# Stacks of the expert attention turned by transposing DMAs, and a ternary MLP with its weights made earlier and an f16 output product

## The edit

The two stacks get a slot for each parity of the sequence and are turned by two transposing DMAs on the sync queue; TensorE's turns and the two copies go. The turned stacks are laid out tile by tile. In stage D each gelu is taken twice, into f32 and into f16, a lower half is subtracted by VectorE or GpSimd, and the output product is made of two f16 products; the sums and the ternary weights are made in the routed stage; x is read from SBUF without a load; the sync queue stores.

```diff
 # expert attention
-    qsT = c.sb("b_qsT", [P, 2, G, N], F16)
-    ksT = c.sb("b_ksT", [P, 2, G, N], F16)
+    qsT = c.sb("b_qsT", [P, 2, TT, G, P], F16)
+    ksT = c.sb("b_ksT", [P, 2, TT, G, P], F16)
...
+            def turn_stacks(b, p):
+                sp.wait_ge(lo_ready, 2 * b + 2)
+                if b > 1:
+                    sp.wait_ge(st_ready, (b - 1) * G * HH)
+                for src, dst, ready in ((qs, qsT, qsT_ready), (ks, ksT, ksT_ready)):
+                    sp.dma_start_transpose(dst[:, p, :, :, :].rearrange("p t g q -> p (t g) q"),
+                                           src[:, p, :, :, :].rearrange("p t h c -> p (t h c)")).then_inc(ready, 16)
...
 # PE, group loop
-                    if g == 1 and next1:
-                        turn_stack(b + 1, 1 - p, qs)
...
-                    if g == 1 and next1:
-                        turn_stack(b + 1, 1 - p, ks)
...
 # PE, start
-            turn_stack(0, 0, qs)
-            turn_stack(0, 0, ks)
-            scores(0, 0, 0)
+            pe.wait_ge(lo_ready, 2)
             turn_x(1, 1)
             qkv(1, 0)
+            scores(0, 0, 0)
...
 # ACT and DVE, group loop
-                    if g == 1 and next1:
-                        q_rows(b + 1, 1 - p)
...
-                    if g == 1 and next1:
-                        k_rows(b + 1, 1 - p)
...
 # routed stage, DVE
+            for j in range(2):
+                last = nc.vector.tensor_reduce(total[:, j:j + 1], w[f"D_W{j + 1}"][:, :], AX_X, ALU.add,
+                                               apply_absolute_value=True)
+            last.then_inc(total_ready, 1)
...
             weights(1)
+            ternary()
             lower(0)
...
 # stage D, PE outputs
-                        nc.tensor.matmul(ps_out[p][:, t, :], h[:, p, j, t * P:(t + 1) * P], wt2[:, j * P:(j + 1) * P],
-                                         start=(j == 0), stop=False)
-                    last = nc.tensor.matmul(ps_out[p][:, t, :], ones_row[:, :], w["D_b2"][:, :],
-                                            start=False, stop=True)
+                        cols = wt2[:, j * P:(j + 1) * P]
+                        nc.tensor.matmul(ps_out[p][:, t, :], hh[:, p, j, s], cols, start=(j == 0), stop=False)
+                        nc.tensor.matmul(ps_out[p][:, t, :], hl[:, p, j, s], cols, start=False, stop=False)
+                    nc.tensor.matmul(ps_out[p][:, t, :], ones_h[:, :], b2h[:, :], start=False, stop=False)
+                    last = nc.tensor.matmul(ps_out[p][:, t, :], ones_h[:, :], b2l[:, :], start=False, stop=True)
...
 # stage D, ACT gelu
-                    nc.scalar.activation(h[:, p, j, :], ps_h[j][:, :], ACT.Gelu, bias=w["D_b1"][:, j:j + 1])\
+                    nc.scalar.activation(hf[:, p, j, :], ps_h[j][:, :], ACT.Gelu, bias=w["D_b1"][:, j:j + 1])
+                    nc.scalar.activation(hh[:, p, j, :], ps_h[j][:, :], ACT.Gelu, bias=w["D_b1"][:, j:j + 1])\
                         .then_inc(h_ready, 1)
...
 # stage D, DVE (GpSimd takes j = 0 and 2 in the same way)
+            x_lo(1)
+            low(0)
+            for i in range(TURNS):
+                if i + 1 < TURNS:
+                    low(i + 1)
+                if i + 2 < TURNS:
+                    x_lo(i + 2)
+                finish(i)
```

More of the change, by code:

```diff
@@ L625, in load @@
                 sp.dma_start(x_in[:, p, :, :], x_all[:, ds(b * TT, TT), :]).then_inc(x_in_ready[p], 16)
+            def turn_stacks(b, p):
[5 more added lines that the diff above has]
+                                           src[:, p, :, :, :].rearrange("p t h c -> p (t h c)")).then_inc(ready, 16)
             load(2, 0)
             load(3, 1)
-            with sp.Fori(1, B // 2 - 1) as i:
-                for p in range(2):
-                    b = 2 * i + p
+            sp.wait_ge(slots_set, 14)
+            turn_stacks(0, 0)
+            for b in range(B - 1):
+                if 2 <= b < B - 2:
                     sp.wait_ge(x_turned, b + 1)
-                    load(b + 2, p)
+                    load(b + 2, b % 2)
+                turn_stacks(b + 1, (b + 1) % 2)
         @block.gpsimd
@@ L738, in qkv @@
                 nc.tensor.matmul(a, xTl[:, s], w["B_wh"][:, :], start=False, stop=True).then_inc(qkv_made, 1)
[L740 to L751, removed]
             def turn_back(b, t):
@@ L778, in scores @@
                         r0 = CH * hh
-                        last = nc.tensor.matmul(ps_sc[:, hh, c0:c1], qsT[r0:r0 + CH, p, g, t * P:(t + 1) * P],
-                                                ksT[r0:r0 + CH, p, g, 0:c1 - c0], start=False, stop=True,
+                        last = nc.tensor.matmul(ps_sc[:, hh, c0:c1].rearrange("p (s q) -> p s q", q=P), qsT[r0:r0 + CH, p, t, g, :],
+                                                ksT[r0:r0 + CH, p, 0:t + 1, g, :], start=False, stop=True,
                                                 skip_group_check=True)
@@ L894, in qkv_hi @@
                 act.wait_ge(qkv_made, 2 * b + t + 1)
+                if t == 0 and not (isinstance(b, int) and b < 2):
+                    act.wait_ge(qsT_ready, 16 * (b - 1))
+                    act.wait_ge(ksT_ready, 16 * (b - 1))
                 src = ps_side[:, 0:SC].rearrange("p (j h f) -> p j h f", j=3, f=F)
                 pair = [P, G * HH, 2, F]
-                nc.scalar.mul(qs[:, t, :, 0:2 * F].rearrange("p h (j f) -> p h j f", f=F),
+                nc.scalar.mul(qs[:, p, t, :, 0:2 * F].rearrange("p h (j f) -> p h j f", f=F),
                               src[:, 0, :, :].unsqueeze(2).broadcast_to(pair), 1.0 / 512)
-                nc.scalar.mul(ks[:, t, :, 0:CH].rearrange("p h (j f) -> p h j f", f=F)[:, :, 0:3:2, :],
+                nc.scalar.mul(ks[:, p, t, :, 0:CH].rearrange("p h (j f) -> p h j f", f=F)[:, :, 0:3:2, :],
                               src[:, 1, :, :].unsqueeze(2).broadcast_to(pair), 1.0 / 64)
@@ L982, in add_max @@
                 dve.wait_ge(max_turned, n + 1)
-                nc.vector.tensor_tensor(qmT[:, g % 2, :], ps_mx, qsT[:, p, g, :], ALU.add).then_inc(qmT_ready, 1)
+                nc.vector.tensor_tensor(qmT[:, g % 2, :].rearrange("p (t q) -> p t q", q=P),
+                                        ps_mx.rearrange("p (t q) -> p t q", q=P), qsT[:, p, :, g, :], ALU.add).then_inc(qmT_ready, 1)
             def divide(b, t):
@@ L1037, in _ @@
             x_lo(0)
-            qkv_lo(0, 0)
-            qkv_lo(0, 1)
-            k_rows(0, 0)
+            qkv_lo(0, 0, 0)
+            qkv_lo(0, 0, 1)
             dve.wait_ge(slots_set, 14)
+            x_lo(1)
+            qkv_lo(1, 1, 0)
             row_max(0, 0)
-            x_lo(1)
-            qkv_lo(1, 0)
             each_batch(dve, batch)
@@ L1183, in stage_b_routed @@
     eight = c.sb("m_eight", [2 * E * C, P], F16)
+    ones = c.sb("m_ones", [P, P])
+    total = c.sb("m_total", [P, 2])
+    scale = c.sb("m_scale", [P, 2])
+    rscale = c.sb("m_rscale", [P, 2])
+    tern = c.sb("m_tern", [P, BANK])
     xT = c.sb("m_xT", [P, PB, 2, 2 * P], F16)
@@ L1215, in stage_b_routed @@
     xy_step = c.sem("m_xy_step")
+    total_ready = c.sem("m_total_ready")
+    sum_ready = c.sem("m_sum_ready")
     def pair_of(u):
@@ L1434, in _ @@
                 count(s)
+            pe.wait_ge(total_ready, 1)
+            pe.wait_ge(consts_set, B2_ZERO)
+            nc.tensor.matmul(ps_row[:, COL:COL + 2], ones[:, :], total[:, :], start=True, stop=True)\
+              .then_inc(sum_ready, 1)
             blocks = w["hl"][:, :, :, :].rearrange("p n l d -> p (n l d)")
@@ L1629, in finish_step, with ternary @@
                     fin_normalise(nc, dve, fin, x_all, g, 1, 0, Q)
+            def ternary():
+                dve.wait_ge(sum_ready, 1)
+                nc.vector.tensor_scalar(scale[:, :], ps_row[:, COL:COL + 2], 1.0 / (4 * D * D), 1e-8, ALU.mult, ALU.max)
+                dve.drain()
+                nc.vector.reciprocal(rscale[:, :], scale[:, :])
+                dve.drain()
+                for j in range(2):
+                    src = w[f"D_W{j + 1}"][:, :]
+                    nc.vector.tensor_scalar(tern[:, :], src, rscale[:, j:j + 1], None, ALU.mult)
+                    dve.drain()
+                    nc.vector.tensor_scalar(tern[:, :], tern[:, :], MAGIC, None, ALU.add)
+                    dve.drain()
+                    nc.vector.tensor_scalar(tern[:, :], tern[:, :], -MAGIC, None, ALU.add)
+                    dve.drain()
+                    nc.vector.tensor_scalar(tern[:, :], tern[:, :], -1.0, 1.0, ALU.max, ALU.min)
+                    dve.drain()
+                    nc.vector.tensor_tensor(tern[:, :], tern[:, :], src, ALU.subtract)
+                    dve.drain()
+                    nc.vector.tensor_tensor(w[f"D_t{j + 1}"][:, :], src, tern[:, :], ALU.add).then_inc(w["D_made"], 1)
+                    dve.drain()
+            dve.wait_ge(w["D_ready"], W_D)
             for q in range(QS):
@@ L2174, in stage_d @@
     C = 4
-    MAGIC = 1.5 * 2.0 ** 23
```

(187 more changed lines are left out.)

45 lines of the change are left out of this document (18 added, 27 removed).

## The computation

```python
# L0_ffn: attention per sequence, 16 heads of 8, causal, then a mixture of experts
wei = jnp.einsum('bhtf,bhsf->bhts', q, k) * d ** (-0.5)
wei = jax.nn.softmax(jnp.where(mask, wei, -jnp.inf), axis=-1)
attn = jnp.einsum('bhts,bhsf->bhtf', wei, v)
...
# L1_ffn
def _ternary(w):
    scale = jnp.maximum(jnp.mean(jnp.abs(w)), 1e-08)
    w_t = jnp.clip(jnp.round(w / scale), -1.0, 1.0)
    return w + jax.lax.stop_gradient(w_t - w)
h = jax.nn.gelu(jnp.einsum('bsd,fd->bsf', x, _ternary(W1)) + b1, approximate=False)
out = jnp.einsum('bsf,df->bsd', h, _ternary(W2)) + b2
```

## Baseline

| what | us |
|---|---|
| median of 3 runs | 1536.38 |
| profiled execution: its time | 1535.41 |
| profiled execution: span | 1533.8 |
| expert attention, 403 to 421: PE, DVE, ACT, POOL busy of 18.0 | 15.11, 12.42, 10.95, 8.30 |
| its scores L779, first and last start | 354.8, 641.6 |
| copy of the turned q stack L908, each | 1.01 |
| copy of the turned k stack L970, each | 0.69 |
| routed stage, VectorE idle before its first m_hl L1607 | 31.46 |
| stage D, gelu L2323 x32, busy in all | 19.8 |
| stage D, output product L2285 x256, busy in all | 36.4 |
| last 79 us (1455 to 1534): PE, DVE, ACT, POOL busy | 67.33, 36.07, 24.49, 14.55 |

### Profiler output for the unedited kernel

How to read it: one execution, slowest core, us unless ns; L and a number is a source line. 1 busy time by engine, 2 the same in 40 slices (tenths; PEclk the granted TensorE clock), 3 DMA queues, 4 the chain that set the end, 5 groups by cost and what they waited for, 6 DMA issues and landing times. The chain is left out here.

```text
span 1533.8 us, 37744 instructions
## 1 busy us (share of the span) xinstructions
PE 1253.1 (82%) x13051; PEld 881.4 (57%) x13051; DVE 1072.5 (70%) x2788; ACT 846.7 (55%) x1794; POOL 826.2 (54%) x1000
## 2 busy tenths in 40 slices
PE   6999999967888888750899876788888899898597
PEld 4777777753444444350566554556666667666465
DVE  4888888854666666652344775988898988887444
ACT  6777777724655565530222226766666777776132
POOL 1334444343444444457852632897887877777312
PEclk9999999986999999855899998999998999999699
DMA  6344444233000000001322320121223112312211
GB/s 193 63 90 89 89 89 89 55 60 141 8 7 7 7 7 3 1 3 51 90 76 74 91 56 15 36 46 33 46 38 71 32 33 41 54 31 45 54 49 35
DMA packets 188814, 80.44 MB, mean 52 GB/s; under 512 B 159507, under 2 KB 180756, under 8 KB 188694
## 3 DMA queue, kind: packets, MB, share of 16 engines
q1 hardware_dynamic: 180662, 56.94, 17.7%
q0 software_dynamic: 6464, 16.79, 3.9%
q10 hardware_dynamic: 1568, 5.11, 0.9%
HBM read 18.38 MB, written 16.52 MB: 23 GB/s over the span
## 5 line engine op out<-in xcount | busy, mean ns | idle before, releaser
L1802 POOL TENSOR_SCALAR_AFFINE_SELECT c_sc<-c_sc 128x1024 f16<-128x1024 f16 x128 | 159.1, 1243 | 94.2 <-DVE c_sc L2074 93.3
L217 POOL TENSOR_TENSOR a_onhl<-a_on,a_onhl 128x384 f16<-128x384 f32 (+1 forms) x96 | 90.2, 944 | 207.1 <-ACT a_onhl L392 207.0
L2074 DVE SCALAR_TENSOR_TENSOR c_sc<-c_ps_sc,c_sc 128x384 f16<-128x384 f32 x256 | 130.1, 549 | 44.4 <-ACT c_sc L2008 43.8
L915 ACT ACTIVATE b_probs<-b_ps_st 128x384 f32<-128x384 f32 x256 | 112.1, 492 | 57.4 <-PE b_ps_st L800 53.8
L1479 ACT ACTIVATE m_hh<-m_ps_h 128x512 f16<-128x512 f32 x78 | 46.6, 597 | 166.2 <-PE m_ps_h L1390 164.7
L1912 PE MATMUL c_ps_sc<-c_qT,c_kT 64*128 64x256 f32 x512 | 96.2, 448 | 49.5 <-DVE c_sc L2074 48.9
L2008 ACT ACTIVATE c_sc<-c_ps_sc 128x384 f16<-128x384 f32 x256 | 112.4, 497 | 36.1 <-PE c_ps_sc L1914 35.9
L975 DVE TENSOR_REDUCE b_negmax<-b_ps_sc 128x4 f16<-128x512 f32 (+1 forms) x128 | 116.7, 956 | 12.5 <-PE b_ps_sc L779 12.5
L1607 DVE SCALAR_TENSOR_TENSOR m_hl<-m_ps_h,m_hh 128x512 f16<-128x512 f32 x78 | 53.8, 689 | 100.8 <-ACT m_hh L1479 100.8
L1785 POOL TENSOR_TENSOR c_oghl<-c_og,c_oghl 128x256 f16<-128x256 f32 x128 | 109.2, 853 | 1.0 <-ACT c_oghl L2016 1.0
L1929 PE MATMUL c_ps_att<-c_vh,c_sc 128*128 128x65 f16 x1536 | 95.1, 197 | 17.9 <-POOL c_sc L1802 17.9
(11 more groups left out here) (316 smaller groups left out, 4439.4 us busy)
## 6 DMA issues: line engine op xcount, KB each, us to landing
moe_rows<-b_zeros ACTq DMA_DIRECT2D x2, 2496.0 KB, 11.8
moe_out<-fin_tiles SPq DMA_DIRECT2D x78, 64.0 KB
a_piece<-in_L_ffn_W_dram POOLq DMA_DIRECT2D x8, 512.0 KB, 5.9
a_x_in<-in_L_attn_x_dram SPq DMA_DIRECT2D x16, 128.0 KB, 5.4
out_dram<-d_final POOLq DMA_DIRECT2D x8, 256.0 KB, 2.7
b_x_in<-x_all SPq DMA_DIRECT2D x14, 128.0 KB, 2.0
c_x_in<-x_all SPq DMA_DIRECT2D x14, 128.0 KB, 2.8
a_piece<-in_L_attn_w_qkv_dram POOLq DMA_DIRECT2D x3, 512.0 KB, 5.6
```

What stands on the lines that cost most here:

```text
L217: nc.gpsimd.tensor_tensor(onhl[:, p, t, 1, m0 * P:m1 * P], on[:, n % 2, 0:(m1 - m0) * P], onhl[:, p, t, 0, m0 * P:m1 * P], ALU.subtract).t ...
L915: nc.scalar.activation(probs[:, g % 2, hh, :], ps_st[hh % 2][:, 0:SC], ACT.Exp, scale=EXP_SCALE)\
L1802: nc.gpsimd.affine_select(out=diag, in_=diag, compare_op=ALU.is_ge, fill=0.0, base=0, pattern=[[0, 4], [0, 2], [1, P]], channel_multiplier ...
L2074: nc.vector.scalar_tensor_tensor(sc[:, (h // 2) % 2, 1, h % 2, :], ps_sc[h % 2][:, 0:SC], SCALE, sc[:, (h // 2) % 2, 0, h % 2, :], ALU.mul ...
```

## On the chip

New time over old: 0.9857, so faster.

The changed kernel takes 1512.85 us (median of 4 runs, 1510.95 to 1516.3) against 1535.7 us before (4 runs, 1531.32 to 1537.82): ratio 0.9857, 95% interval 0.9828 to 0.9886, so 22.85 us less. The profiled executions span 1512.2 and 1533.8 us, 21.6 us apart. The time went as follows; a point in time is the start of the last (or first) instruction of its kind in the trace.

The account below looks back on a forecast made before the run. The prediction took the serial loop between row maxima to pace the attention and the f32 output product to bound the last stage's turns. Savings of 15 us net and 12 us made 27 us: 1509 us, range 1496 to 1522.

Parts of the forecast that it names:

- The attention: Expert attention: one interval between row maxima shortens by 1.15 us in 15 batches, 17 us; about 2 us lost at start.
- The forecast interval of 3.35 us: Expert attention: first of four intervals between row maxima falls from 4.5 to about 3.35 us without turning and copies.
- The DMAs stay off the path: Expert attention: a pair of transposing DMAs takes 5 to 6 us, hidden except about 2 us once at the start.
- the forecast 10: Expert attention: transposing DMAs have about 10 us from the lower halves to the scores that need them.
- The way to a slower kernel that was feared: Expert attention: DMA pair takes 13 us, each batch waits 3 us, adding 45 us, near 1554 us; chance slower 0.03.
- The ternary weights made earlier: Last stage's start: making the ternary weights moves into the routed stage, where the vector engine has 31 us idle.
- given back, as forecast: Last stage: doubled first gelus and the longer drain give back much of the start's saving; no separate size given.
- The last stage (D, the ternary MLP): Last stage, ending the kernel: earlier ternary weights and shorter turns, less what is given back, save 12 us.
- near 7.2 us a turn: Last stage: each turn falls from 8.08 us, with eight gelus of 0.62 us and about 2.2 us of loop.
- the forecast's loop: Last stage: gelu, lower half, x_lo, first hidden product add about 2.2 us to ScalarE's eight gelus each turn.

## Review

### Why the prediction held in the sum and missed in one term

The forecast was 1509 us, between 1496 and 1522; measured were 1512.85 us.

**The main cause of the outcome.** The changed kernel is 22.85 us faster (1512.85 against 1535.7) mostly because the expert attention no longer turns its stacks on TensorE nor copies them out of PSUM: with that part of the change alone the kernel took 1518.65 us against 1535.42. The time lay in the loop that paces this stage, row maxima to row maxima: in the one head group of four that held the turning, the interval was 4.50 us and became 3.2 us. Put back one after another, TensorE's 16 transposes made it 3.86 us and ScalarE's 1.01 us copy with its waits, ahead of the group's exponentials, 4.50 us; VectorE's 0.69 us copy added nothing to it. With all three back the kernel took 1538.32 us. Of this interval TensorE's time and ScalarE's copy have about equal shares, 0.68 and 0.64 us. The distance from first to last scores tells them apart less well, because the granted clock changed with each step: the transposes added 2.6 us to it at a clock that rose from 0.92 to 0.98, ScalarE's copy 14.1 us at one that fell to 0.96; at the full clock the copy cost 0.66 us a sequence, some 10 us.

**The attention, forecast 17 us less and 2 us more at the start: right in mechanism, near in size.** The time from the first to the last row maxima fell by 17.6 us, and the start cost 0.4 us. The forecast interval of 3.35 us was 3.2 us. What the forecast did not have is TensorE's clock. A sequence at the full granted clock went from 17.94 to 16.41 us, 1.5 us less, but most sequences after the change took 17.1 to 17.5 us. From 385 to 609 us the granted clock was 0.96 before and 0.91 to 0.92 in the four kernels with the changed attention (the changed kernel, the one with the attention part alone and two that change only the last stage); in the three with TensorE's transposes put back it was 0.98, 0.96 and 0.95, though the transposing DMAs run in these too. Over the 15.75 sequences between the first and the last scores the changed kernel took 269.2 us, 17.1 each, 10.8 us more than at 16.41; the kernel before took 286.9 us, 18.2 each, 4.4 us more than at 17.94. Within one kernel the price can be read from its sequences. The changed kernel's from 393.79 to 410.22, at a granted clock of 1.00, and from 427.51 to 444.84, at 0.90 (the same views for the kernel before are 17.94 us at 1.00 and 19.30 us at 0.91):

```profile
393.79:410.22 16.43, 13.64 (x168) 6.38 (x168) 11.82 (x30) 9.97 (x25) 8.43 (x15) 1.00 0.20 42
427.51:444.84 17.33, 15.00 (x168) 6.83 (x168) 11.81 (x29) 9.97 (x25) 8.33 (x15) 0.90 0.18 38
```

The number of instructions is the same but for one, VectorE, ScalarE and GpSimd are as busy, and TensorE's busy time is 1.36 us longer. Only two of the changed kernel's fifteen sequences ran at the full clock, eight of the kernel before, so most of the 6 us between the two went to the clock; that is read from the traces, and no run changed the clock alone. Why the clock is lower without the transposes stays open.

**The DMAs stay off the path: right.** The forecast was 5 to 6 us for a pair. Each lands in 3.2 us, and k is issued 1.3 us behind q, so the pair takes 4.5 us. The time there is turned out nearer to 8 us than to the forecast 10: the pair issued from 400.90 is for scores that start at 408.8. Beside the zeroing stores at the start the k stack took 7.6 us, issued at 366.6 for scores at 375.3. The way to a slower kernel that was feared, a wait in every sequence, did not occur.

**The ternary weights made earlier: right.** In the routed stage they were made from 690.1 to 697.7, in the time when VectorE waits for the first hidden product (720.35). With that the first residual of stage D starts 18.9 us behind stage C's last rows, against 21.7 us before. Most of the 10 us that the making took was given back, as forecast: ScalarE now makes sixteen gelus for the first two turns, from 1440.83 to 1450.2, and VectorE's first residual, at 1451.44, stands in its program behind the second turn's lower halves, though the first output product had ended at 1449.6.

**The last stage (D, the ternary MLP), forecast 12 us less: the size of one term was wrong.** It gave 5.3 us: 2.9 us at its start, 0.7 us in the seven turns between the first residual and the last, 1.7 us behind the last residual, where the sync queue's store lands in 2.3 us (the GpSimd queue's took 2.7 us, and 0.78 us for its issue). The failed step is "near 7.2 us a turn": it stayed at 8.10 us. The forecast took ScalarE's eight gelus (5.0 us) and 2.2 us that hang on them for the bound, and its sum had no term for VectorE's own work in a turn, the normalising above all. That took 1.11 us before and takes 2.88 us now, because GpSimd subtracts two lower halves in the same time (1.16 us each, the first started 0.06 us ahead of it). With GpSimd's two subtractions left out the normalising took 1.12 us and a turn 6.82 us, and that turn was the forecast's loop, 4.6 us of gelus and 2.2 us behind them; with the two moved to VectorE the normalising took 1.12 us and most turns 7.60 us. The f16 output product did take TensorE off the path (31.73 of 45 us busy from 1455 to 1500, against 42.65), and the turn became VectorE's, not ScalarE's. That the sum came within 4 us of the measured time is in part luck, as two misses have opposite signs: 12 us were forecast for this stage against 5.3, and 15 us for the attention with its start against 17.2.

The Trainium skill, SBUF — State Buffer, section "Who interferes with whom", says that a VectorE `tensor_scalar` in a mode that takes both port pairs and a GpSimd instruction hold the shared pair one at a time, each for its whole length, and that the one that starts first makes the other wait. The trace agrees that one waits for nearly the whole of the other: single instructions of the normalising reach 1280 ns against a median of 341 ns, 0.94 us longer, most of one GpSimd subtraction, and the group of four ends at 1465.78, after GpSimd's two have ended at 1465.19. On the order it agrees for the first pair only; GpSimd's second subtraction is shown to start 0.03 us after VectorE's second instruction (1464.03 and 1464.00), and it is VectorE's that took 1.27 us. In which mode VectorE's instructions ran, no run here shows.

### What to carry to other kernels

Find the loop that paces a stage and look at its intervals one by one: a 1.01 us copy on ScalarE ahead of the loop's exponentials, with its waits, made the interval 0.64 us longer, though ScalarE is busy only 61% of the time. When an engine's work is shared with another, look at what the second one runs at the same moment: halving VectorE's subtractions by GpSimd here made VectorE's turn 0.5 us longer (8.10 against 7.60 us), not 1.3 us shorter. And read a stage's gain together with the granted clock of both traces: a gain of 1.5 us a sequence at the full clock came out as 1.1 us.

### What the runs showed of the hardware

- A GpSimd subtraction of two SBUF operands (128x512, 1.16 us) held up VectorE's `tensor_scalar` from SBUF to SBUF: four of 128x128 took 2.88 us beside two of them and 1.12 us without.
- A transposing DMA of 128x1024 f16 from SBUF to SBUF landed in 3.2 us, one of 128x2048 in 4.3 us; beside 5 MB of stores of zeros one of the former took 7.6 us.
- With 16 transposes per sequence more for TensorE the granted clock of the stretch was higher (0.98 against 0.92), and the distance between first and last scores grew by 2.6 us where the one interval cost 10 us. The cause is open.
- With the same work for every engine, a sequence of the attention took 16.43 us at a granted clock of 1.00 and 17.33 us at 0.90.
